# Graph layer on one core: edge records in two planes, rings of five, and a block's VectorE work in two halves

### What does this kernel compute?

```python
def _L0_gnn_ref(x, idx, elem, Ws, bs, aw, ab):
    feats = jnp.einsum('nd,hdo->hno', x, Ws) + bs[:, None, :]       # 4 heads of 64
    aw_src, aw_dst, aw_e = (aw[:, :O], aw[:, O:2 * O], aw[:, 2 * O])
    a_s = jnp.einsum('hno,ho->hn', feats, aw_src)
    a_d = jnp.einsum('hno,ho->hn', feats, aw_dst)
    src, dst = (idx[0], idx[1])
    score = a_s[:, src] + a_d[:, dst] + aw_e[:, None] * elem[None, :] + ab[:, None]
    w = jnp.exp(-jax.nn.relu(score / 20.0))
    dst_f = feats[:, dst]
    seg = lambda vals: jax.ops.segment_sum(vals, src, num_segments=N)
    pooled = jax.vmap(lambda wi, fi: seg(wi[:, None] * fi))(w, dst_f)
    row_sum = jax.vmap(lambda wi: seg(wi))(w)
    return jnp.transpose(pooled / row_sum[:, :, None], (1, 0, 2)).reshape(N, H * O)

x = x + gnn(xn) + mix(xn)           # xn = layernorm(x); mix: 4 layers of attention and GELU feed-forward
x = x + ffn(layernorm(x))
```

### What does the change do?

The records are read into another place of the arena, and VectorE copies their node and row fields into two contiguous planes (`node`, `row`), from which the gather takes its indices and the one-hot its rows. The rings of gathered rows and of one-hots go from four buffers to five, and the gather issued at edge item k is that of block k + 1 instead of k. The first three gathers are issued after the copies, the next two at edge item 0. VectorE's part of a block is split: the reduction of scores, the adds to `acc`, the score add and the register loads stay in "edge"; weighing (`weigh`) and both one-hots move to "edge_half", half a block later, where ScalarE's exponential already was. In the estimated order the items "edges", "rows" and the first block are moved back by 30, 35 and 35 us (the number 1.45 * EC + 10 is 1170 for EC = 800, and 1.5 * EC is 1200).

```diff
-    edges_at = sorted_half + 1.45 * EC + 10.0
+    edges_at = sorted_half + 1.5 * EC
     beside.append((edges_at, ("edges",)))
-    beside.append((edges_at + 25.0, ("rows",)))
+    beside.append((edges_at + 18.0, ("records",)))
+    beside.append((edges_at + 30.0, ("rows",)))
...
-        inside = edges_at + 45.0 <= at <= added - 20.0 and sum(b <= i for b in between) % 2 == 1
+        inside = edges_at + 50.0 <= at <= added - 20.0 and sum(b <= i for b in between) % 2 == 1
...
         blocks.append((k * apart, ("edge", k)))
-        if 2 <= k <= NB + 1:
-            blocks.append(((k + 0.5) * apart, ("edge_exp", k)))
+        if k <= NB + 2:
+            blocks.append(((k + 0.5) * apart, ("edge_half", k)))
...
-        rec = arena[:, 0:3 * SLOTS].rearrange("p (n k) -> p n k", k=3)
-        ga = 3 * SLOTS
-        g_ring = [arena[:, ga + i * TE * ROW:ga + (i + 1) * TE * ROW] for i in range(4)]
-        ga += 4 * TE * ROW
-        oh_ring = [arena[:, ga + i * TE * R:ga + (i + 1) * TE * R] for i in range(4)]
+        node, row = arena[:, 0:SLOTS], arena[:, SLOTS:2 * SLOTS]
+        ga = 2 * SLOTS
+        g_ring = [arena[:, ga + i * TE * ROW:ga + (i + 1) * TE * ROW] for i in range(NG)]
+        ga += NG * TE * ROW
+        oh_ring = [arena[:, ga + i * TE * R:ga + (i + 1) * TE * R] for i in range(NG)]
...
+        EARLY = 3
+        ga = 2 * SLOTS + EARLY * TE * ROW
+        rec = arena[:, ga:ga + 3 * SLOTS].rearrange("p (n k) -> p n k", k=3)
...
     # GpSimd (gather)
-                                         bass.IndirectOffsetOnAxis(ap=rec[:, TE * j + i, 0:1].bitcast(I32), axis=0))\
-                        .then_inc(d_g[j % 4], 16)
+                                         bass.IndirectOffsetOnAxis(ap=node[:, TE * j + i:TE * j + i + 1].bitcast(I32),
+                                                                   axis=0)).then_inc(d_g[j % NG], 16)
...
-                elif stage == "edges":
-                    e.wait_ge(d_recload, 16)
+                elif stage == "records":
+                    e.wait_ge(rec_set, 1)
                     e.wait_ge(d_table, 16 * NGR)
-                    for j in range(min(4, NB)):
+                    for j in range(EARLY):
                         gather(j)
-                elif stage == "edge" and 4 <= at[0] < NB:
-                    e.wait_ge(e_full[1], at[0] - 3)
-                    gather(at[0])
+                elif stage == "edge":
+                    k, = at
+                    if k == 0:
+                        e.wait_ge(d_rows, 16 * 8)
+                        for j in range(EARLY, NG):
+                            gather(j)
+                    elif 4 <= k < NB - 1:
+                        e.wait_ge(e_full[1], k - 3)
+                        gather(k + 1)
...
     # ScalarE
-                elif stage == "edge_exp":
+                elif stage == "edge_half" and 2 <= at[0] <= NB + 1:
...
     # VectorE
+                elif stage == "records":
+                    e.wait_ge(d_recload, 16)
+                    e.tensor_copy(node.bitcast(I32), rec[:, :, 0].bitcast(I32))
+                    e.tensor_copy(row, rec[:, :, 1]).then_inc(rec_set, 1)
...
                 elif stage == "edge":
                     k, = at
-                    if k == 0:
-                        e.wait_ge(d_recload, 16)
-                        e.wait_ge(d_rows, 16 * 8)
...
-                    if 3 <= k <= NB + 2:
-                        weigh(k - 3)
...
                     if 2 <= k <= NB + 1:
                         scores(k - 2)
+                    if 3 <= k <= NB + 2:
+                        row_at = [e.value_load(tids[0:1, i:i + 1], min_val=0, max_val=(NT - 1) * ROW)
+                                  for i in (2 * (k - 3), 2 * (k - 3) + 1)]
+                elif stage == "edge_half":
+                    k, = at
+                    if k == 0:
+                        e.wait_ge(d_rows, 16 * 8)
+                        e.wait_ge(rec_set, 1)
+                    if k >= 3:
+                        weigh(k - 3)
                     if k < NB:
                         one_hot(k)
                         one_hot_T(k)
-                    if 3 <= k <= NB + 2:
-                        row_at = [e.value_load(tids[0:1, i:i + 1], min_val=0, max_val=(NT - 1) * ROW)
-                                  for i in (2 * (k - 3), 2 * (k - 3) + 1)]
```

More of the change, by code:

```diff
@@ L290, in build_program @@
         ACC = max(NT * ROW, 13000)
+        NG = 5
         acc = sb("acc", [P, ACC])
-        arena = sb("arena", [P, max(3 * SLOTS + 4 * TE * ROW + 4 * TE * R + 4 * BLK // 2, 8448 + PAIRS * GT * R)])
+        arena = sb("arena", [P, max(2 * SLOTS + NG * TE * (ROW + R) + 4 * BLK // 2, 8448 + PAIRS * GT * R)])
         as3 = sb("as3", [P, NT * 3 * HG], BF16)
@@ L370, in build_program @@
         tid_i = cum[0:TP, 16:16 + 2 * TJ].bitcast(I32)
-        rec = arena[:, 0:3 * SLOTS].rearrange("p (n k) -> p n k", k=3)
-        ga = 3 * SLOTS
-        g_ring = [arena[:, ga + i * TE * ROW:ga + (i + 1) * TE * ROW] for i in range(4)]
-        ga += 4 * TE * ROW
-        oh_ring = [arena[:, ga + i * TE * R:ga + (i + 1) * TE * R] for i in range(4)]
-        ga += 4 * TE * R
-        ohT_ring = [arena[:, ga + i * BLK // 2:ga + (i + 1) * BLK // 2].bitcast(BF16) for i in range(4)]
[L382 to L388, removed]
+        node, row = arena[:, 0:SLOTS], arena[:, SLOTS:2 * SLOTS]
[3 more added lines that the diff above has]
+        oh_ring = [arena[:, ga + i * TE * R:ga + (i + 1) * TE * R] for i in range(NG)]
+        ga += NG * TE * R
+        ohT_ring = [arena[:, ga + i * BLK // 2:ga + (i + 1) * BLK // 2].bitcast(BF16) for i in range(4)]
+        last = ga + 4 * BLK // 2
+        EARLY = 3
+        ga = 2 * SLOTS + EARLY * TE * ROW
+        rec = arena[:, ga:ga + 3 * SLOTS].rearrange("p (n k) -> p n k", k=3)
+        ga += 3 * SLOTS
+        ewT = arena[:, ga:ga + RC * P].rearrange("p (c n) -> p c n", c=RC)
+        ga += RC * P
+        rowsT, ew_hi, ew_mid, ew_lo = (arena[:, ga + i * RC * P // 2:ga + (i + 1) * RC * P // 2].bitcast(BF16)
+                                       .rearrange("p (c n) -> p c n", c=RC) for i in range(4))
+        assert ga + 2 * RC * P <= last
         ew_parts = (ew_hi, ew_mid, ew_lo)
@@ L397, in build_program @@
         ones, tri = arena[:, 8000:8000 + P], arena[:, 8000 + P:8000 + P + R]
-        g_of = lambda j: g_ring[j % 4].rearrange("p (t n) -> p t n", t=TE)
+        g_of = lambda j: g_ring[j % NG].rearrange("p (t n) -> p t n", t=TE)
         uacc = Wqkv[DEPTH % 2][:, 0:PAIRS * D].rearrange("p (q n) -> p q n", q=PAIRS)
@@ L444, in build_program @@
         d_table, d_q, d_qin = sem("d_table"), sem("d_q"), [sem(f"d_qin{i}") for i in range(3)]
-        d_g = [sem(f"d_gather{i}") for i in range(4)]
+        d_g = [sem(f"d_gather{i}") for i in range(NG)]
         d_xo, d_sw, d_swin = sem("d_xo"), sem("d_sw"), [sem(f"d_swin{i}") for i in range(NSW)]
@@ L461, in build_program @@
         oh_set, ohT_set, sc_set, p_set = sem("oh_set"), sem("ohT_set"), sem("sc_set"), sem("p_set")
-        as_set, ew_set, tot_set, join_set, sw_set, wbd_zero = sem("as_set"), sem("ew_set"), sem("tot_set"), sem("join_set"), sem("sw_set"), sem("wbd_zero")
+        as_set, rec_set, ew_set, tot_set, join_set, sw_set, wbd_zero = sem("as_set"), sem("rec_set"), sem("ew_set"), sem("tot_set"), sem("join_set"), sem("sw_set"), sem("wbd_zero")
         lg_set, pbd_set = sem("lg_set"), sem("pbd_set")
@@ L490, in build_program @@
         qn_of = lambda s: gT[0:R, 2000:2000 + GT * D] if s == END else qn
-        gathered = lambda j: (d_g[j % 4], 16 * TE * (j // 4 + 1))
+        gathered = lambda j: (d_g[j % NG], 16 * TE * (j // NG + 1))
         sc_of = lambda j: esc[:, j % 2 * TE * HG:(j % 2 + 1) * TE * HG]
@@ L1077, in one_hot @@
             def one_hot(j):
-                e.tensor_tensor(oh_ring[j % 4].rearrange("p (t r) -> p t r", t=TE),
+                e.tensor_tensor(oh_ring[j % NG].rearrange("p (t r) -> p t r", t=TE),
                                 bc(iota_row[:, :].unsqueeze(1), [P, TE, R]),
-                                bc(rec[:, TE * j:TE * j + TE, 1:2], [P, TE, R]), ALU.is_equal).then_inc(oh_set, 1)
+                                bc(row[:, TE * j:TE * j + TE].unsqueeze(2), [P, TE, R]), ALU.is_equal).then_inc(oh_set, 1)
             def one_hot_T(j):
@@ L1645, in _ @@
                             for i in range(TH * h, TH * (h + 1)):
-                                o = e.matmul(ps_sum[h], oh_ring[j % 4][:, i * R:(i + 1) * R], g_of(j)[:, i, :],
+                                o = e.matmul(ps_sum[h], oh_ring[j % NG][:, i * R:(i + 1) * R], g_of(j)[:, i, :],
                                              start=i == TH * h, stop=i == TH * (h + 1) - 1)
```

### Where does the old version spend its time?

One profiled execution on the slowest core, in us unless ns is written; L12 is line 12 of the kernel. 1 busy time (PEld: TensorE's weight loads), 2 busy tenths in 40 slices (PEclk: granted clock), 3 DMA queues, 4 the chain that ended last, 5 costly groups with the idle time before them and its releaser, 6 DMA issues.

```text
span 3788.3 us, 43891 instructions
## 1 busy us (share of the span) xinstructions
PE 3340.4 (88%) x13948; PEld 2349.4 (62%) x13948; DVE 2364.0 (62%) x6183; ACT 1167.4 (31%) x2072; POOL 1975.9 (52%) x1745
## 2 busy tenths in 40 slices
PE   6787999999899999999778888888898988779979
PEld 4565566666666666766556666666666656545557
DVE  6897879844444444444367767765666666459951
ACT  2332223333323333323233333334333342222220
POOL 2220002777777777777747767755767767510000
PEclk8899999999999999999989999999999999889989
DMA  3332011222322222322144444454455545731224
GB/s 95 106 98 88 31 43 39 40 46 46 79 40 46 46 46 40 71 54 46 34 116 131 131 128 129 130 150 125 142 142 146 137 138 135 100 63 66 79 105 151
DMA packets 226435, 338.51 MB, mean 89 GB/s; under 512 B 52502, under 2 KB 180009, under 8 KB 225956
## 3 DMA queue, kind: packets, MB, share of 16 engines
q0 software_dynamic: 67840, 119.33, 16.1%
q1 hardware_dynamic: 120452, 161.93, 13.2%
q10 hardware_dynamic: 37920, 54.45, 4.5%
HBM read 247.40 MB, written 87.29 MB: 88 GB/s over the span
## 4 chain that ended last, share of the span: by engine, by line
POOL 28%; PE 27%; DVE 20%; issue 14%; DMA 5%; ACT 3%; another core or an unknown queue 3%; DVEq 1%; SPq 0%; ACTq 0%; POOLq 0%
POOL edge_records L749 25%; PE bank_e L1646 6%; PE bank_v L1604 5%; PE bank_a L1589 4%; PE bank_v L1664 3%; PE bank_v L1754 2%; POOL arena L718 2%; DMA arena<-edge_weight_parts 1%; DVE arena L1074 1%; DVE st L946 1%; DMA arena<-gather_table,arena 1%; DVE acc L1313 1%; DVE h L970 1%; PE bank_a L1508 1%
## 5 line engine op out<-in xcount | busy, mean ns | idle before, releaser
L749 POOL DMA_INDIRECT edge_records<-acc x800 | 965.4, 1207 | 619.9 <-issue 619.9
L718 POOL DMA_INDIRECT arena<-gather_table,arena x880 | 944.2, 1073 | 498.5 <-issue 243.5
L1589 PE MATMUL bank_a<-hT,W_sb 128*128 128x500 f32 (+1 forms) x1664 | 719.3, 584 | 58.8 <-ACT hT L768 47.0
L1604 PE MATMUL bank_v<-W_sb,gT 128*125 128x256 f32 x3200 | 740.6, 385 | 1.9 <-issue 1.8
L1604 PEld LDWEIGHTS bank_v<-W_sb,gT 128*125 128x125 f32 x3200 | 596.3, 190 | 112.6 <-issue 26.1
L1589 PEld LDWEIGHTS bank_a<-hT,W_sb 128*128 128x128 f32 x1664 | 319.8, 195 | 387.7 <-issue 308.2
L1646 PE MATMUL bank_e<-arena 128*125 128x260 f32 x1760 | 479.9, 419 | 4.9 <-DVE acc L1313 3.5
L768 ACT ACTIVATE gT<-bank_a,cols 128x500 f32<-128x500 f32 (+1 forms) x416 | 273.3, 661 | 336.1 <-PE bank_a L1589 283.8
L1646 PEld LDWEIGHTS bank_e<-arena 128*125 128x125 f32 x1760 | 335.9, 201 | 57.3 <-DVE acc L1313 4.3
L1074 DVE TENSOR_TENSOR arena<-arena 128x1024 f32<-128x1024 f32 x220 | 269.0, 1223 | 129.2 <-issue 65.8
L768 ACT ACTIVATE hT<-bank_a,cols 128x500 f32<-128x500 f32 (+1 forms) x208 | 145.8, 747 | 534.7 <-PE bank_a L1437 434.6
(11 more groups left out here) (274 smaller groups left out, 4422.6 us busy)
## 6 DMA issues: line engine op xcount, KB each, us to landing
residual<-xs SPq DMA_DIRECT2D x60, 500.0 KB
xs<-residual SPq DMA_DIRECT2D x60, 500.0 KB
arena<-edge_rows ACTq DMA_DIRECT2D x220, 125.0 KB
queries<-qT_out SPq DMA_DIRECT2D x48, 500.0 KB
qT_in<-queries ACTq DMA_DIRECT2D x39, 500.0 KB
arena<-gather_table,arena POOLq DMA_INDIRECT x880
edge_records<-acc POOLq DMA_INDIRECT x800
slice_weights<-arena SPq DMA_DIRECT2D x12, 1000.0 KB, 5.0
```

What stands on the lines that cost most here:

```text
L718: e.indirect_dma_start(g_of(j)[:, i, :], None, table_d, bass.IndirectOffsetOnAxis(ap=rec[:, TE * j + i, 0:1].bitcast(I32), axis=0))\
L749: e.indirect_dma_start(rec_d, bass.IndirectOffsetOnAxis(ap=pos_i[:, f:f + 1], axis=0), r3[:, f, :], None).then_inc(d_rec, 16)
L1589: o = e.matmul(b[:, 0:n], W[:, k, f * P:(f + 1) * P], hv[:, k, 0:n], start=k == 0, stop=k == KC - 1)
L1604: o = e.matmul(b[0:R, i % 2 * D:(i % 2 + 1) * D], gv[:, f, i * R:(i + 1) * R], W2_sb[:, f * D:(f + 1) * D], start=False, stop=f == FB - 1 ...
```

### How long did it take before?

| what | before |
|---|---|
| time, median of 3 runs | 3813.3 us (3808.86 to 3829.07) |
| profiled execution, its own time | 3790.56 us |
| its span | 3788.3 us |
| TensorE (PE) busy | 3340.4 us, 88% |
| VectorE (DVE) busy | 2364.0 us, 62% |
| GpSimd (POOL) busy | 1975.9 us, 52% |
| ScalarE (ACT) busy | 1167.4 us, 31% |
| 700 to 1850 us of the span (scatter on POOL): PE busy, granted clock | 1098.7 of 1150 us, 0.99 |
| 1900 to 2350 us (edge blocks): PE busy, granted clock | 382.2 of 450 us, 0.93 |
| 2600 to 3200 us (edge blocks): PE busy, granted clock | 530.7 of 600 us, 0.94 |
| 3200 to 3350 us (last edge blocks): PE busy, granted clock | 119.7 of 150 us, 0.89 |

### What did the forecast say?

TensorE and GpSimd were taken to share the limit in the 220 edge blocks. Gains of about 55 us from waits for adds, 10 us from the records and 10 us of clock sum to 75 us: 3740 us, range 3685 to 3795.

### Faster or slower?

The edit cost 3.8% of the run time.

The changed kernel takes 3959.36 us in the median (3943.46 to 3962.92) against 3811.08 us for the kernel before on the same chip: ratio 1.0379, interval 1.0352 to 1.0405. It is slower by 3.8%, where 3740 us were forecast. The ratios here are worked out from the single fast runs and differ a little from the quotient of two medians.

The account below looks back on a forecast made before the run.

Parts of the forecast that it names:

- The step that failed first: the price of the half block: Edge blocks: weighing ends half a block before TensorE's sums; a layer norm between could raise waits 81.2 to 110 us, 3840 us; slower 0.08.
- The 10 us of clock regained: TensorE in the edge blocks: fewer pauses raise its granted clock, 0.93 there against 0.99 before the blocks; estimated gain 10 us.
- The second: Edge blocks: two thirds of TensorE's 81.2 us of waits for VectorE's adds were to go, about 55 us.
- The third: Before the edge blocks: the later "rows" item takes most of TensorE's 22.0 us record-load pause; counted as 10 us.
- GpSimd's gathers cost what they did: Edge blocks: the gathers were to stay as they are, 944.2 us of gathers on GpSimd.
- its idle time was indeed mostly a wait for TensorE: GpSimd in the edge blocks: its 255 us of idle time are mostly waits for TensorE to free a ring buffer.

### Why was the prediction wrong?

It forecast 3740 us and a gain of 75 us; the kernel lost 148 us.

**The main cause is the place of VectorE's weighing** (the multiply of a block's gathered rows by their weights). Before, VectorE weighed a block's rows at the head of an edge item (a block's share of the planned order), while TensorE could still be at the item's sums, the matmuls that add an earlier block's weighed rows up by source node. So the rows for the next item were ready early, and no wait of TensorE is put down to the weighing. The change moved the weighing behind the wait for those sums, the adds of the sums to `acc`, two register loads, and the transformer's work that lies between an item and its second half. TensorE then waited 194.0 us at the sums for it, and 29.8 us more whose releaser is not named. With the weighing alone put back at the head, the ratio to the kernel before fell from 1.0379 to 1.0060; with the split of VectorE's item made alone in the kernel before, it was 1.0332; with the split undone and all else kept, 1.0034.

**What in that place costs.** The chain sums, adds, weighing, next sums costs little by itself: with the weighing right behind the score add, the last instruction before the loads, the ratio was 1.0059, as good as at the head. With the register loads taken out from in front of the weighing and the weighing left half a block later, it was 1.0235. So the loads make about 1.4 points of the loss (0.80 us in a block, where the chain sets the pace) and the half block's distance, with residual adds and layer norms of the transformer in it, about 1.8 points. The trace of the changed kernel divides the 194.0 us by what VectorE did between score add and weighing: nothing but the loads in 63 waits of 98.6 us, a layer norm in 10 waits of 55.1 us, a residual add in 15 of 27.4 us, other work of the transformer in 4 of 12.8 us.

**The step that failed first: the price of the half block.** The prediction named it as the strongest way to a slower end: a layer norm on VectorE between weighing and sums, some 30 us more waits and 3840 us, with a chance of 0.08. The mechanism is there, but its price and its frequency were far too low: TensorE's waits at the sums came to 223.8 us, of which layer norms account for 55.1 us. The prediction counted how far ahead of the sums the weighing ends in the planned order. It missed that the new place, behind the wait for the sums of the block before, closes a loop between the two engines in every block, and that the register loads moved into that loop.

**The 10 us of clock regained had the wrong sign.** The mean granted clock among the blocks fell from 0.94 to 0.91. The place of the weighing is not the whole reason, since it was 0.91 with the split undone too. Against that trace the changed kernel's is 124.3 us longer: 94.5 us of pauses and 29.8 us in which the same matmuls took longer. What a pause costs beyond its length differs from place to place. After pauses of 3.74 and 2.27 us with 0.32 us of matmuls between them, the granted clock from 2510 to 2518 us was 0.50, the lower of TensorE's two levels (1.2 GHz instead of 2.4), and the eight sums of a block took 3.83 us. After a pause of 2.24 us at 2755 us it was 1.00, and the same sums took 2.02 us. The Trainium skill ("TensorE: Matmul & The Clock Gate", What's actually happening) has these two levels; the two times, a factor of 1.9 apart, agree.

**The second: two thirds of TensorE's 81.2 us of waits for VectorE's adds, about 55 us, were to go, since VectorE would no longer stand in front of late gathers and of ScalarE's exponential.** In the changed kernel VectorE's waits for both did nearly go (52.1 us still bear the exponential's name, but 49 of these 57 waits last 0.79 to 0.81 us, the time of the register loads), and TensorE's for the adds fell by 40.0 us to 41.2 us. But that was no gain, as TensorE now stood at the sums for longer. Where the weighing did not hold it there, the gain did not come: with the split undone the waits for the adds were 96.4 us. VectorE's 34.2 us in front of the gathers were gone in that kernel as well, but of the 62.7 us in front of the exponential 46.8 were left, since the exponential was half a block ahead of the weighing as before. And VectorE then stood for 52.9 us (before 20.7 us) in front of the next transfer in its order, the row numbers and weights, whose loads are issued no earlier than before; three of TensorE's longest waits, 7.85 to 11.62 us, follow it directly. Others follow a layer norm, which no ring shortens. Whether these transfers land late for their place in the order or for the busier DMA engines in the last blocks, and whether earlier issue would give the gain, was not tried.

**The third: 10 us from the later "rows" item.** The pause of 22.0 us for the records did vanish: from 1850 to 1950 us TensorE was busy for 90.0 us instead of 63.7, and with the split undone for 93.1 us. But the first sums came 15.3 us later (1965.6 against 1950.3 us), and with the split undone TensorE was busy for 1216.5 us from 1950 to 3400 us, where it was 1242.4 us before. The whole rest of the change measured 1.0034, so nothing of the term reached the end.

**What held.** GpSimd's gathers cost what they did (1058 against 1073 ns), and its idle time was indeed mostly a wait for TensorE: it rose from 176.0 to 383.9 us with TensorE's waits. The fifth buffer did not shorten it: with the split undone it was 183.9 us.

### What carries over to other kernels?

When an instruction is moved in an in-order queue, look not only at how far ahead of its reader it is, in the planned order, but at which wait it now stands behind. Behind a wait for its own reader it closes a loop, and everything between that wait and the instruction, register loads included, is paid wherever the loop sets the pace. Removing the wait that a queue shows can move it to the next thing that is late in the same order, so count as gain only what no later item of the queue would hold up.

### What did the runs show of the hardware?

- Two register loads on VectorE's queue, 304 ns each in the median, leave 0.80 us between two VectorE instructions; with the loads elsewhere the next instruction starts 0.08 us after the start of the one before. The Trainium skill ("DMA: Bandwidth & Descriptors", Latency and other measured facts) gives a `tensor_load` a floor of about 600 ns; here the measurement decides, about half of it.
- VectorE started the weighing only after everything ahead of it in its order, also where its data had been ready for longer: at 2971.30 us behind a layer norm that began at 2965.93 us, though ScalarE's exponential for it had ended before 2960 us. The Trainium skill ("PSUM — Partial Sum Buffer", Engine vs sequencer instructions) calls VectorE's queue strictly first in, first out; the traces agree: put ahead of the wait for the sums, the same instruction released none of TensorE's waits; put behind that wait, it released 194.0 us of them.
